# A fused transformer layer on eight cores: weights and tables reordered at the opening, and the Q groups copied out of PSUM by VectorE

### What does this kernel compute?

```python
# layer 0 (seq_preln)
x = x + attn(layernorm(x), Wq, Wk, Wv, Wo, bo)   # q, k rotated (RoPE), causal softmax
x = x + ffn(layernorm(x), W_r, W_k, W_v, mu_r, mu_k)

# ffn, with x_prev = x shifted by one position
xr = mu_r * x + (1.0 - mu_r) * x_prev
xk = mu_k * x + (1.0 - mu_k) * x_prev
r = sigmoid(einsum('btc,dc->btd', xr, W_r))
k_act = square(relu(einsum('btc,dc->btd', xk, W_k)))
out = r * einsum('btc,dc->btd', k_act, W_v)
```

### Which lines change?

The ScalarE copy of each Q group becomes a VectorE copy, with a semaphore for the K copies (`Gk`) and one for the Q copies (`Gq`). Whoever needs both waits for both. The Wv loads wait for the identity matrix (`s_id`) instead of the first x tile, and the tables' load (`("first", 1)`) gets an earlier rank with one more condition in the ordering model. All orders are made anew from the model.

```diff
-    add(("first", 1), "SP", 2.6, [("x", "L", 3)], 6.0, ("h", 2.2))
+    add(("first", 1), "SP", 2.6, [("x", "L", 3), ("wv", 7)], 0.1, ("h", 2.2))
...
-        add(("pw", "L", t), "POOL", 1.0, [("st", "L", t)], 0.5)
+        add(("pw", "L", t), "POOL", 1.3, [("st", "L", t)], 0.5)
...
-            add(("gev",) + g, "ACT", 0.58, [me] + ([("rope", a - 3)] if a >= 3 and b == 0 else []), 1.5)
+            add(("gev",) + g, "DVE" if b else "ACT", 0.72 if b else 0.58, [me] + ([("rope", a - 3)] if a >= 3 else []), 1.5)
...
-        if what != "T":
+        if what == "G":
+            mine = ("gev",) + g
+            if a:
+                plan.tasks[mine][2].append(("gev", "G", a - 1, b))
+        elif what != "T":
...
-            add(("swap", u), "SP", 4 * 0.6, [("gev", "G", u, 1)] + ([("swap", u - 1)] if u else []), 0.5, ("h", 0.8))
+            add(("swap", u), "SP", 4 * 0.6, [("gev", "G", u, 1), ("gev", "G", u, 0)] + ([("swap", u - 1)] if u else []), 0.5, ("h", 0.8))
...
-        add(("wv", k), "POOL", 0.6, [("wv!", k - 1)] if k else [("x", "L", 0)], 0.0 if k < 4 else 0.4, ("s", 1.4))
+        add(("wv", k), "POOL", 0.6, [("wv!", k - 1)] if k else [("first!", 0)], 0.0 if k < 4 else 0.6, ("s", 1.4))
...
-                if before >= 0:
+                if before >= 0 and KINDS[before] == "G":
+                    t.wait_ge(evac[("Gk", "Gq")[GROUPS[before][2]]], GROUPS[before][1] + 1)
+                elif before >= 0:
                     t.wait_ge(evac[KINDS[before]], NTH[before] + 1)
...
-                    a.copy(raw[u % 3][:, 512 * kq_i:512 * kq_i + 512], bank_of(g)).then_inc(evac["G"], 1)
+                    a.copy(raw[u % 3][:, 512 * kq_i:512 * kq_i + 512], bank_of(g)).then_inc(evac["Gk"], 1)
...
+                elif what == "gev":
+                    g = key[1:]
+                    _, u, kq_i = g
+                    if u >= 3:
+                        v.wait_ge(d_rope, u - 2)
+                    v.wait_ge(p_done["G"], nth(g))
+                    v.tensor_copy(raw[u % 3][:, 512:1024], bank_of(g)).then_inc(evac["Gq"], 1)
...
-                        wait_x_landed(g, "L", 0)
+                        g.wait_ge(s_id, 16)
...
-                    g.wait_ge(evac["G"], 2 * u + 2)
+                    g.wait_ge(evac["Gk"], u + 1)
+                    g.wait_ge(evac["Gq"], u + 1)
```

More of the change, by code:

```diff
@@ L184, in _static_tasks @@
         if u % 2:
-            add(("swap", u), "POOL", 4 * 0.7, [("gev", "G", u, 1)] + ([("swap", u - 1)] if u else []), 0.05, ("s", 0.8))
+            add(("swap", u), "POOL", 4 * 0.7, [("gev", "G", u, 1), ("gev", "G", u, 0)] + ([("swap", u - 1)] if u else []), 0.05, ("s", 0.8))
         else:
-            add(("swap", u), "SP", 4 * 0.6, [("gev", "G", u, 1)] + ([("swap", u - 1)] if u else []), 0.5, ("h", 0.8))
+            add(("swap", u), "SP", 4 * 0.6, [("gev", "G", u, 1), ("gev", "G", u, 0)] + ([("swap", u - 1)] if u else []), 0.5, ("h", 0.8))
         w = [("swap", u), ("cs", c) if c else ("first", 1)]
@@ L638, in _build_nc @@
         p_done = {k: sem("p_" + k) for k in ("T", "Vact", "Vdve", "G", "O", "R", "K", "F")}
-        evac = {k: sem("e_" + k) for k in ("T", "Vact", "Vdve", "G", "O", "R", "K", "F")}
+        evac = {k: sem("e_" + k) for k in ("Gk", "Gq", "T", "Vact", "Vdve", "G", "O", "R", "K", "F")}
         p_sc, p_na, p_nb = sem("p_sc"), sem("p_na"), sem("p_nb")
@@ L1155, in sync @@
                     s = u % 3
-                    sy.wait_ge(evac["G"], 2 * u + 2)
+                    sy.wait_ge(evac["Gk"], u + 1)
+                    sy.wait_ge(evac["Gq"], u + 1)
                     for d0, s0 in ((32, 0), (96, 64), (0, 32), (64, 96)):
```

### What did one profiled run look like?

One profiled execution on the slowest core, in us unless ns is written; L12 is line 12 of the kernel. 1 busy time (PEld: TensorE's weight loads), 2 busy tenths in 40 slices (PEclk: granted clock), 3 DMA queues, 4 the chain that ended last, 5 costly groups with the idle time before them and its releaser, 6 DMA issues.

```text
span 619.8 us, 13816 instructions; the slowest of 8 cores (612.0 to 619.8 us)
## 1 busy us (share of the span) xinstructions
PE 566.7 (91%) x4640; PEld 259.1 (42%) x4640; DVE 342.8 (55%) x644; ACT 354.4 (57%) x442; POOL 154.7 (25%) x292
## 2 busy tenths in 40 slices
PE   1599799599999999999997799999999999999996
PEld 0143344244444444444443344444444444443442
DVE  3302872467862568751446586453826376859624
ACT  1143555266767778678777467877788775020320
POOL 5601773134231343220444123012011001100000
PEclk9999999899999999999999599999999999999999
DMA  8999679855462365655867649614692433662312
GB/s 178 191 162 209 138 127 120 195 164 155 143 122 52 97 191 149 175 135 112 192 122 121 104 111 201 151 47 123 141 115 90 139 119 103 165 177 100 136 69 103
DMA packets 75779, 84.31 MB, mean 136 GB/s; under 512 B 52032, under 2 KB 52032, under 8 KB 75712
## 3 DMA queue, kind: packets, MB, share of 16 engines
q1 hardware_dynamic: 64448, 62.45, 38.6%
q0 software_dynamic: 11264, 20.98, 22.0%
HBM read 60.33 MB, written 19.92 MB: 129 GB/s over the span
## 4 chain that ended last, share of the span: by engine, by line
PE 74%; DMA 11%; DVE 8%; issue 4%; ACT 1%; POOL 1%; SPq 1%; DVEq 0%; ACTq 0%; POOLq 0%
PE psF L717 12%; PE psO L804 11%; PE psF L731 9%; PE psF L738 9%; PE psF L746 8%; PE psF L708 8%; PE psF L755 7%; PE psA L774 7%; PE psB L774 4%; DMA wvs<-wv 3%; DMA xs<-x 3%; DMA aot<-ao 3%; DMA swp<-raw 3%; DVE tmp L1048 1%; DVE swp L945 1%
## 5 line engine op out<-in xcount | busy, mean ns | idle before, releaser
L831 ACT ACTIVATE er<-psA 128x1024 bf16<-128x1024 f32 (+1 forms) x160 | 157.1, 982 | 101.5 <-PE psA L774 101.0
L831 ACT ACTIVATE er<-psB 128x1024 bf16<-128x1024 f32 (+1 forms) x128 | 123.6, 966 | 0.0
L1117 POOL TENSOR_SCALAR_AFFINE_SELECT er<-er 128x256 bf16<-128x256 bf16 (+1 forms) x96 | 54.4, 573 | 225.3 <-ACT er L831 220.8
L804 PEld LDWEIGHTS psO<-vsb,er 128*128 128x128 bf16 x2176 | 82.0, 98 | 60.2 <-issue 48.9
L804 PE MATMUL psO<-vsb,er 128*128 128x65 bf16 x2176 | 96.7, 195 | 5.8 <-POOL er L1117 3.9
L774 PE MATMUL psA<-kq 64*128 64x512 bf16 (+2 forms) x384 | 61.9, 346 | 11.9 <-DVE kq L952 10.0
L731 PE MATMUL psF<-wo,aot 128*128 128x512 bf16 x256 | 63.5, 387 | 3.8 <-DMA aot<-ao 3.2
L755 PE MATMUL psF<-wfs,ka 128*128 128x512 bf16 x256 | 59.8, 379 | 0.4 <-DVE tmp L1048 0.4
L854 ACT CAST raw<-psF 128x512 bf16<-128x512 f32 x64 | 37.4, 586 | 39.5 <-PE psF L717 22.7
L708 PE MATMUL psF<-wvs,h1a 128*128 128x512 bf16 x192 | 49.2, 399 | 9.2 <-DMA wvs<-wv 7.8
L945 DVE TENSOR_TENSOR swp<-swp,cs 128x1024 bf16<-128x1024 bf16 x32 | 22.9, 717 | 48.5 <-DMA swp<-raw 48.3
(11 more groups left out here) (64 smaller groups left out, 642.9 us busy)
## 6 DMA issues: line engine op xcount, KB each, us to landing
xs<-x SPq DMA_DIRECT2D x32, 512.0 KB, 4.7
x2s<-xs SPq DMA_DIRECT2D x16, 512.0 KB, 3.9
xs<-x2s SPq DMA_DIRECT2D x16, 512.0 KB, 4.3
out<-xs SPq DMA_DIRECT2D x16, 512.0 KB, 2.9
swp<-raw SPq DMA_DIRECT2D x64, 64.0 KB, 3.0
swp<-raw POOLq DMA_DIRECT2D x64, 64.0 KB, 3.2
wo<-wo POOLq DMA_DIRECT2D x16, 256.0 KB, 7.1
h2s<-h2p SPq DMA_DIRECT2D x12, 256.0 KB, 2.3
```

The costliest lines, as they stand in the source:

```text
L804: ins = t.matmul(ps_o[:, o:o + VW], er[n % 2][:, e:e + 128], vsb[:, VT * J + VW * (2 * p + hb):VT * J + VW * (2 * p + hb) + VW], start=(J ...
L831: a.activation(er[n % 2][:, 1024 * j:1024 * j + 1024].rearrange("p (a b) -> p a b", a=2)[:, :, 0:w], ps_s[j][:, :].rearrange("p (a b) -> p ...
L1117: g.affine_select(ap, ap, pattern, ALU.is_ge, 0.0, base=0, channel_multiplier=-1).then_inc(g_mask, 1)
```

### How long did it take before?

| | before |
|---|---|
| median of 3 runs | 623.3 us (623.17 to 623.95) |
| profiled execution | 621.39 us, span of its slowest core 619.8 us |
| PE (TensorE matmul) busy | 566.7 us, 91% |
| DVE (VectorE) busy | 342.8 us, 55% |
| ACT (ScalarE) busy | 354.4 us, 57% |
| POOL (GpSimd) busy | 154.7 us, 25% |
| chain that ended last | PE 74%, DMA 11%, DVE 8%, issue 4% |

### What happened to the run time?

The edit cost 2.2% of the run time.

| | before | after |
|---|---|---|
| median | 623.2 us (622.1 to 624.0, 6 runs) | 637.0 us (636.4 to 638.0, 6 runs) |
| ratio to before | 1 | 1.0219, 95% interval 1.0197 to 1.024 |
| span of the slowest core | 619.8 us | 635.1 us |
| PE busy / rest of the span | 566.7 / 53.1 us | 574.3 / 60.8 us |
| mean granted clock, two dies | 0.982, 0.983 | 0.970, 0.966 |

The kernel is 2.2% slower.

A forecast was written before the change was run, and what follows sets the result against it. TensorE was taken as the bound, busy 566.7 of 619.8 us. Opening 0 to +0.3 us, earlier ropes worth 1 to 2 us, against a possible 4 to 6 us loss: predicted 622.0 us, range 613 to 629.

The forecast's parts named there:

- TensorE bounds the kernel: Whole kernel: TensorE's matmuls busy 566.7 of 619.8 us, so a moved copy is worth only what it takes from TensorE's waits.
- The copies take 0.69 us on VectorE for 0.59 on ScalarE: Middle of the kernel: 32 copies leave ScalarE (19 us) and come to VectorE (22 us).
- Nothing moves in the opening: Opening: identity lands 0.2 us after the x tile if anything, tables stay at 3.4 us; sum 0 to +0.3 us.
- Side by side, the two copies bring the rope forward: Middle: K and Q copies run together, ropes up to 0.6 us a group earlier; gain 1 to 2 us.
- The way to the other side: Middle: Q copy behind a swap-waiting rope stops TensorE's two-bank groups; costs 4 to 6 us, 628 us; slower overall 0.33.
- The clock dips after a stop: Middle: after TensorE's two-bank groups stop, the clock dips too; counted within the 4 to 6 us of that slower case.

### Why was the prediction wrong?

The main cause first: the change made the kernel 2.2% slower (637.0 us for 623.2, ratio 1.0219, 1.0197 to 1.024) because the model that orders every queue, given 32 more tasks on VectorE, put the layer norms of the next chunk one to three ropes later (the four norms by 1, 2, 2 and 3 ropes). Their transposes came up to 18 us late (94.8 for 77.2 us, median of the cores), 28 instead of 55 of the 64 V matmuls of chunk 1 were issued inside the attention of chunk 0, and TensorE fell from 26.0 busy us at a clock of 1.00 to 19.3 at 0.82 between 80 and 106 us. A second wait came at 184 us (4.7 us for the transposes of chunk 2). The old kernel with six of these norms held back, and nothing moved, issued 25 of the 64 and was 12.1 us behind at 11% of its matmul columns, where the changed kernel was 9.6 us behind; so this first loss is the norms' place. It did not have the second wait, for which late norms are thus not enough. The changed kernel with the norms' rank moved from 2.0 to 1.6, ahead of the ropes, issued 51 of the 64, had no wait for transposes at 184 us, and was only 0.54% slower than the old one (0.13 to 0.95%). About half of what it won back came by 190 us, the other half between 237 and 359 us, where it was not traced to the norms.

Point by point:

- *TensorE bounds the kernel, so a copy that changes engine is worth only what it takes out of TensorE's waits.* Right. VectorE and ScalarE came to 57% and 53%, and all of the loss is TensorE's: 7.7 us more outside its busy time and 7.6 us more busy with the same matmuls at a lower clock.
- *The copies take 0.69 us on VectorE for 0.59 on ScalarE, 22 us for 19.* Right: 22.2 us for 18.8, in the trace after.
- *Nothing moves in the opening, 0 to +0.3 us: the identity lands 0.2 us after the x tile.* The instants were right, the price missed. In the traces of the slowest cores GpSimd was released at 4.64 us instead of 4.86, 0.2 us earlier (on the core after, the x tile itself had landed by 4.63 us), and the tables were issued at 3.40 us for 3.39, as foreseen. But the first K copy came 2.5 us earlier (41.9 for 44.4 us, median of the cores), a head start that was gone by the second rope (64.6 us in both). With the opening's edits alone, and the Q copies left on ScalarE, the kernel took 620.5 us, ratio 0.9959 (0.9928 to 0.9991), a gain of 0.4% and not a loss. Its orders, too, were made anew, far beyond the opening, and the traces show this gain between 315 and 359 us, not at the start.
- *Side by side, the two copies bring the rope forward, 1 to 2 us in all.* This step failed. With the old orders kept and the Q copies alone moved to VectorE the kernel took 628.7 us, ratio 1.0105 (1.0069 to 1.0142): 1% slower. Its ropes came later, the second at 65.9 us for 64.6 and the ninth at 118.8 for 114.7.
- *The way to the other side: a Q copy behind a waiting rope stops TensorE's two banks, 628 us.* This mechanism is real, but it was a part of what that kernel with the old orders paid. TensorE waited 8.9 us for Q copies on VectorE: 3.5 us at 305 us for one behind a rope, whose swap VectorE awaited for 7.4 us, and 5.2 us at 114 us for one behind the statistics of a norm, whose x tile it awaited for 7.2 us. That the kernel took 628.7 us, near the 628 us of this rival, is thus luck in part. In the changed kernel the wait for Q copies was only 1.9 us. The Trainium skill, PSUM — Partial Sum Buffer, section "Engine vs sequencer instructions", says that "ScalarE/VectorE/GpSimdE queues are strict FIFO"; by that rule, a copy behind a rope must wait for the rope's DMA, and the trace of that kernel agrees: the copy began at 308.12 us, behind the rope that had waited until 306.05.
- *The step that failed most, and that the prediction did not have: what the remade orders cost stood in its sum at nothing.* It costed the 32 copies as if all else kept its place. But the change edits the model from which all five queues are made, and the diff's small edit changed every one of them. With the changed kernel's orders kept and the Q copies put back on ScalarE the kernel was 2.7% slower than before (ratio 1.027, 1.0236 to 1.0303). So the order, with the copies at the places that the model's times give them, makes at least the measured loss, and within that order VectorE is, if anything, the slightly better place for the copy (2.2 against 2.7%, with intervals that just touch). This is why the time fell outside the range of 613 to 629 us.
- *The clock dips after a stop.* Foreseen as a part of the rival, and half of the loss on the slowest core. In a thinly filled stretch, after waits of 0.16 to 0.70 us and within one of 1.35 us, the granted clock fell at 97 us to 0.50, the 1.2 GHz level. It stayed there for 10 us, and a wait of 2.79 us came within them. The windows around it, after:

```profile
84.00:96.00 12.00, 10.08 (x94) 4.64 (x91) 10.74 (x24) 5.56 (x7) 7.89 (x16) 1.00 0.74 138
97.00:107.00 10.00, 5.87 (x45) 2.46 (x45) 5.97 (x13) 4.27 (x5) 2.74 (x6) 0.50 0.85 97
108.00:118.00 10.00, 10.00 (x60) 4.78 (x59) 1.21 (x3) 2.91 (x6) 3.26 (x6) 1.00 0.84 166
```

The Trainium skill, TensorE: Matmul & The Clock Gate, Part 1, puts it so: "the default state is throttled, and activity releases the throttle". The trace agrees in direction: the clock fell when the filler ran out and was full again from 108 us, with dense groups back to back.

What stays open: why the kernel with the old orders and the copies on VectorE loses about half of its 1% only after 220 us; how much of the opening's 0.4% is its earlier start; what the orders of some of these kernels gain between 237 and 359 us; and what, beside late norms, makes the wait at 184 us.

### What carries over to other kernels?

Where a program orders the queues, a change to one task is a change to the whole order. Compare the queues before and after, and look first at work that comes late by its rank and feeds the filler of the next stage: here the norms, which VectorE's ranks serve after the copies and the ropes, were what kept TensorE full in the attention.

Ask the ordering model, too. Its own end went from 587.8 to 603.0 us, which is the sign and nearly the size (15.2 us for 13.8). In the four other kernels whose orders it made it has the sign each time, and up to about twice the size: 585.5 us with the opening's edits alone (measured 0.4% faster), 608.0 us with the Q copies on VectorE alone (1.9% slower), 605.9 us with the old kernel's norms held back (2.0% slower) and 595.4 us with the changed kernel's norms ahead (0.5% slower).

To tell an engine's cost from the order's, freeze the order and move only the engine, and then the other way round. Both together (1% slower with the old orders and the copies on VectorE, 2.7% slower with the new orders and the copies on ScalarE) said what neither the change nor its halves could.

### What did the runs show of the hardware that was not expected?

Short waits in a stretch short of filler cost clock as well as time. The slowest core after spent 7.7 us more outside its matmuls than the slowest core before, and 7.6 us more in the same 4640 matmuls. Its mean granted clock was 0.963 over 635.1 us, for 0.980 over 619.8 us before. With the two levels 0.50 and 1.00 this is, by an estimate, 47 us at the lower level for 25. Ten of these 22 us are those from 97 to 107 us, in which TensorE was busy for 5.87 us at 0.50; others lie between 44 and 80 us, where the clock was 0.86 and 0.85 (44 to 70, 70 to 80) for 1.00 before. The kernel before, with the gaps of its attention filled (26.00 of 26 us busy from 80 to 106), ran at 1.00 there.
